# A mixture-of-experts layer behind per-batch adapters: the adapters' B matrix laid out by rank and loaded in two transfers, with some TensorE work in another order

**Profiler page.** The page is one execution under the profiler, slowest core; times in us unless marked ns, Lnnn a source line. Parts: engine busy times, 40 slices in busy tenths (PEclk is TensorE's granted clock), DMA queues, the critical chain, the costliest instruction groups (busy, mean ns, idle before and its releaser), DMA issues.

```text
span 288.6 us, 4958 instructions
## 1 busy us (share of the span) xinstructions
PE 267.6 (93%) x1326; PEld 218.0 (76%) x1326; DVE 131.3 (46%) x293; ACT 125.0 (43%) x236; POOL 113.6 (39%) x93
## 2 busy tenths in 40 slices
PE   8978599999985999999999999999999999999980
PEld 4448488888864778788888888888888888888870
DVE  3483433699974766655323232323333333333310
ACT  5363434465125577464333333343334333434331
POOL 0012123000080446646374545365465555552333
PEclk9997879999996999999999999999999999999998
DMA  6999998999998799555656556565476565565255
GB/s 231 417 361 145 286 404 307 328 422 361 333 376 290 246 403 264 104 117 88 131 93 128 90 110 116 125 99 121 79 141 103 112 112 114 91 128 74 37 75 73
DMA packets 18726, 55.08 MB, mean 191 GB/s; under 512 B 2512, under 2 KB 2528, under 8 KB 18352
## 3 DMA queue, kind: packets, MB, share of 16 engines
q0 software_dynamic: 8848, 21.06, 38.3%
q1 hardware_dynamic: 9856, 33.72, 33.7%
HBM read 39.83 MB, written 22.81 MB: 217 GB/s over the span
## 4 chain that ended last, share of the span: by engine, by line
PE 70%; DMA 12%; DVE 10%; ACT 2%; SPq 2%; issue 2%; POOLq 1%; POOL 0%; ACTq 0%
PE bank L992 18%; PE bank L1049 12%; PE bank L1051 12%; PE bank L1050 12%; PE bank L1033 6%; PE bank L872 4%; DMA b_st<-b_parts 4%; DMA yg<-y_rows,idx_g 3%; PE bank L1040 3%; DVE weights L586 3%; DMA b_raw<-in_b_rows 3%; DMA b_parts<-b_hl 2%; DVE q_val L735 1%; PE bank L859 1%; PE bank L903 1%
## 5 line engine op out<-in xcount | busy, mean ns | idle before, releaser
L838 POOL DMA_INDIRECT out<-scaled,idx_s x39 | 61.9, 1587 | 80.4 <-ACT scaled L539 42.7
L1049 PE MATMUL bank<-weights,yt_hi 128*128 x156 | 65.4, 419 | 0.0
L825 POOL DMA_INDIRECT yg<-y_rows,idx_g x39 | 43.6, 1118 | 52.9 <-issue 44.5
L1051 PE MATMUL bank<-weights,yt_hi 128*128 x156 | 61.6, 395 | 0.0
L1050 PE MATMUL bank<-weights,yt_lo 128*128 x156 | 61.5, 394 | 0.0
L992 PE MATMUL bank<-weights,it_hi 128*128 x160 | 55.0, 387 | 0.8 <-ACT scaled L539 0.8
L586 DVE TENSOR_TENSOR yt_lo<-bank,yt_hi 128x512 fp32r<-128x512 f32 x39 | 27.0, 692 | 57.4 <-ACT yt_hi L558 57.4
L558 ACT CAST yt_hi<-bank 128x512 fp32r<-128x512 f32 x39 | 22.9, 587 | 53.4 <-PE bank L1033 53.4
L553 ACT ACTIVATE inter<-bank 128x256 f32<-128x256 f32 x39 | 15.0, 385 | 53.3 <-PE bank L1051 53.3
L776 DVE TENSOR_TENSOR inter<-inter,bank 128x256 f32<-128x256 f32 x39 | 16.4, 420 | 47.6 <-ACT inter L553 47.6
L992 PEld LDWEIGHTS bank<-weights,it_hi 128*128 128x128 f32 x160 | 29.8, 188 | 7.0 <-issue 1.1
(11 more groups left out here) (145 smaller groups left out, 295.0 us busy)
## 6 DMA issues: line engine op xcount, KB each, us to landing
raw<-in_experts SPq DMA_DIRECT2D x24, 512.0 KB, 9.5
y_rows<-y_sb SPq DMA_DIRECT2D x16, 256.0 KB, 5.2
out<-in_x SPq DMA_DIRECT2D x8, 512.0 KB, 6.3
x_raw<-in_xT SPq DMA_DIRECT2D x7, 512.0 KB, 9.2
y_rows<-in_x SPq DMA_DIRECT2D x2, 1536.0 KB, 9.4
b_st<-b_parts SPq DMA_DIRECT2D x6, 256.0 KB, 8.8
wt_raw<-in_wT SPq DMA_DIRECT2D x4, 256.0 KB, 3.9
w_nat<-in_w SPq DMA_DIRECT2D x1, 1024.0 KB, 7.4
```

The source lines that it names most:

```text
L825: pool.indirect_dma_start(yg[:, s], None, y_rows, bass.IndirectOffsetOnAxis(idx_g[:, t:t + 1], 0)).then_inc(yg_in[s], 16)
L838: pool.indirect_dma_start(out, bass.IndirectOffsetOnAxis(idx_s[:, t:t + 1], 0), scaled[:, s], None, compute_op=ALU.add).then_inc(added[s], 16)
L1049: mm(ps_h[par][:], yt_hi[:, par, k], hi(e_up, k), start=(k == 0), stop=False)
L1051: final = mm(ps_h[par][:], yt_hi[:, par, k], lo(e_up, k), start=False, stop=(k == KD - 1))
```

**Old kernel.**

| what | before |
|---|---|
| median of 3 runs | 290.59 us (290.1 to 292.63) |
| profiled execution's own time | 290.4 us |
| its span | 288.6 us |
| TensorE matmul busy | 267.6 us (93%) |
| VectorE / ScalarE / GpSimd busy | 131.3 / 125.0 / 113.6 us |
| b_st<-b_parts, 6 transfers of 256 KB | 8.8 us median from issue to landing |
| first stage, until the last `delta` | about 85 us |

**Computes.**

```python
H = einsum('btd,od->bto', x, W)                       # 512 x 512
xa = einsum('btd,brd->btr', x, A[adapter_idx])        # rank 16
y = H + einsum('btr,bor->bto', xa, Bm[adapter_idx]) * scalings[adapter_idx]
logits = dot(y, w_gate)                               # 2048 x 8
top_logits, top_idx = top_k(logits, 2)
weights = softmax(top_logits)
# tokens sorted by expert, then for each expert e:
inter = silu(y_e @ wi_0[e]) * (y_e @ wi_1[e])         # 512 -> 256
out = x + sum over the two experts of weights * (inter @ wo[e])
```

**Patch.**

`b_parts` is laid out (part, rank, adapter, column) in DRAM instead of (part, adapter, rank, column), so that one rank's values for all adapters are one run of 16 KB. `b_st` is filled by two transfers, of 64 and 32 partitions, in place of six of 16 partitions. TensorE loads the adapters' numbers into registers one at a time just before `delta` for batches 0 to 3, and in two pairs around `base(3, 1)` for batches 4 to 7, in place of all eight ahead of the gate product. `logits(6)` and `logits(7)` stand before `base(2, 1)` instead of after it. The 32 list products stand in batch 5 instead of batch 6. In the last tile the second half of the down product goes to another PSUM bank, and its wait for ScalarE is gone.

```diff
--- before.py
+++ after.py
@@ -90,7 +90,7 @@
 
 def build(nc, xT, x, wT, w, a_all, b_rows, b_all, experts, consts, late_consts, zeros, out):
     y_rows = nc.dram_tensor("y_rows", (TOKENS, D), F32).ap()
-    b_parts = nc.dram_tensor("b_parts", (2, ADAPTERS, RANK, D), F32).ap()
+    b_parts = nc.dram_tensor("b_parts", (2, RANK, ADAPTERS, D), F32).ap()
 
     start = nc.sbuf_base + (-nc.sbuf_base) % 64
 
@@ -382,14 +382,15 @@
             load_x(3)
             sp.wait_ge(b_lo_done, 1)
             for part in range(2):
-                sp.dma_start(b_parts[part].rearrange("a r n -> (a r) n"), b_hl[:, part].bitcast(F32)).then_inc(b_stored, 16)
+                sp.dma_start(b_parts[part].rearrange("r a n -> a r n"), b_hl[:, part].bitcast(F32)).then_inc(b_stored, 16)
             load_x(4)
             load_x(5)
             sp.wait_ge(b_stored, 32)
             sp.wait_ge(g8_done, 1)
             for part, rows in enumerate((slice(0, 2 * THIRD), slice(2 * THIRD, AROWS))):
-                for g in range(rows.start // RANK, rows.stop // RANK):
-                    sp.dma_start(b_st[g * RANK:(g + 1) * RANK].bitcast(F32), b_parts[part].rearrange("a r n -> r a n")).then_inc(b_in, 16)
+                n = (rows.stop - rows.start) // RANK
+                sp.dma_start(b_st[rows].bitcast(F32).rearrange("p a n -> p (a n)"),
+                             b_parts[part].rearrange("r a n -> r (a n)").unsqueeze(0).to_broadcast([n, RANK, ADAPTERS * D])).then_inc(b_in, 16)
             load_x(6)
             load_x(7)
             load_expert(0)
@@ -534,7 +535,7 @@
 
                         nc.scalar.activation(scaled[:, par, 0:D // 2], ps_o[par][:, 0:D // 2], ACT.Copy, scale=w_tile[:, i])
                         act.wait_ge(t_down, t)
-                        nc.scalar.activation(scaled[:, par, D // 2:D], ps_o[1 - par][:, D // 2:D], ACT.Copy, scale=w_tile[:, i]).then_inc(t_scaled, 1)
+                        nc.scalar.activation(scaled[:, par, D // 2:D], ps_h[1 - par][:, D // 2:D], ACT.Copy, scale=w_tile[:, i]).then_inc(t_scaled, 1)
                     else:
                         nc.scalar.activation(scaled[:, par], ps_o[par][:], ACT.Copy, scale=w_tile[:, i]).then_inc(t_scaled, 1)
 
@@ -887,10 +888,11 @@
             def adapter_of(b):
                 return pe.value_load(adapter_b[0:1, b:b + 1], min_val=0, max_val=ADAPTERS - 1)
 
-            def delta(b, a):
+            def delta(b, a=None):
+                a = adapter_of(b) if a is None else a
                 pe.wait_ge(xa_lo_done, b + 1)
                 if b == 0:
-                    pe.wait_ge(b_in, 16 * 2 * GROUPS)
+                    pe.wait_ge(b_in, 32)
                 rows = b_st[:, bass.ds(a, 1)].rearrange("p a n -> p (a n)")
                 for j in range(2):
                     mm(ps_y[(2 * b + j) % Y_RING][:], xa_st[:, b, j * P:(j + 1) * P], rows, start=False, stop=True).then_inc(y_done, 1)
@@ -929,7 +931,6 @@
                 nc.tensor.transpose(ps_wg[:, c * EXPERTS:(c + 1) * EXPERTS], g8[:, c * P:(c + 1) * P], const(C_EYE, EXPERTS, EXPERTS))
             nc.tensor.transpose(ps_g, g8[:, D:], const(C_EYE, EXPERTS, EXPERTS)).then_inc(w_gate_done, 1)
             base(1, 0, (2, 3))
-            adapter = [adapter_of(b) for b in range(BATCHES)]
             pe.wait_ge(gate_copied, 1)
             for b in range(BATCHES):
                 final = mm(ps_gate[:, b * EXPERTS:(b + 1) * EXPERTS], select[:, b], g_all[:], start=True, stop=True)
@@ -942,39 +943,42 @@
             logits(0)
             first_product(3)
             logits(1)
-            delta(0, adapter[0])
+            delta(0)
             logits(2)
             first_product(4)
             base(1, 1)
             logits(3)
             first_product(5)
-            delta(1, adapter[1])
+            delta(1)
             logits(4)
             first_product(6)
             base(2, 0)
             logits(5)
             first_product(7)
-            base(2, 1)
             logits(6)
             logits(7)
-            delta(2, adapter[2])
+            base(2, 1)
+            delta(2)
             base(3, 0)
             pe.wait_ge(setup_done, 1)
             pe.wait_ge(chosen_done, 1)
             all_chosen = chosen[:].rearrange("p t e -> p (t e)")
             mm(ps_rank, upper[:], all_chosen, start=True, stop=True)
             mm(ps_count, ones[:], all_chosen, start=True, stop=True).then_inc(rank_done, 1)
+
+            late_adapter = [adapter_of(b) for b in (4, 5)]
             base(3, 1)
-            delta(3, adapter[3])
+            late_adapter += [adapter_of(b) for b in (6, 7)]
+            delta(3)
             for b in range(4, BATCHES):
                 base(b, 0)
-                if b == 6:
+                if b == 5:
                     pe.wait_ge(onehots_done, 1)
                     for i in range(ENTRIES):
                         final = mm(ps_list, r_eq[:, i // 2, :, i % 2], q_val[:, i // 2, :, :, i % 2].rearrange("p v t -> p (v t)"), start=(i == 0), stop=(i == ENTRIES - 1))
                     final.then_inc(list_done, 1)
                 base(b, 1)
-                delta(b, adapter[b])
+                delta(b, late_adapter[b - 4])
 
             def split(e):
                 pe.wait_ge(w_lo_done, PAIRS * (e + 1))
@@ -999,10 +1003,8 @@
 
             def last_down(t, par, e):
                 for half in range(2):
-                    if half == 1:
-                        pe.wait_ge(t_scaled, t - 2)
                     for n in range(3 * KM):
-                        final = down_product(ps_o[par ^ half], par, e, n, slice(half * D // 2, (half + 1) * D // 2))
+                        final = down_product((ps_o[par], ps_h[1 - par])[half], par, e, n, slice(half * D // 2, (half + 1) * D // 2))
                     final.then_inc(t_down, 1)
 
             def step(t, par):
```

**Effect.** Slower: a run takes 7.9% more time than it did.

The changed kernel takes 313.15 us (median of 4 runs, 312.25 to 316.77) against 290.35 us for the kernel before in the same comparison: a ratio of 1.079, 95% interval 1.069 to 1.090. It is 7.9% slower, where 284.7 us was forecast. Some executions of a kernel run in a slower state; medians in this document are of all runs, ratios and intervals of the fast runs alone.

A forecast was written before the change was run, and what follows sets the result against it. TensorE was taken to bound most of the span. A gain of 6 us plus 1 of clock, minus 0.6 and about 0.5 of DMA queueing, gave 5.9 us: 284.7 us, range 280.5 to 288.7.

The forecast's parts named there:

- 1.5 MB at some 300 GB/s: Load of b_st before the first delta: estimated at 5 to 6 us, landing near 26 to 28 instead of 32.8.
- the way to the other side: b_st's two large transfers spread badly over engines, landing 3 us later; list wait adds 1: 295 us; over 1% slower 0.08.
- The size of the best case: Ahead of delta(0): earlier b_st landing gains 5 to 6 us, up to 3.4 more if the clock doesn't fall.
- The reading of the 161 GB/s: DMA from 21 to 33 us, fully busy yet slow: six copies each fill 16 partitions from 2 KB pieces.
- The register loads' gap of 1.86 us: TensorE idling at 20.8 us while eight adapter registers are loaded: removed, 1.9 us.
- the half-rate stretch behind it: TensorE at half rate after the register loads, until 26.4 us: removed along with them.
- TensorE came to the first `delta`: TensorE would reach delta(0) near 27 to 28 us; it idled from 29.6 before.
- The new wait for the one-hots of the list products: List products after base(5,0) wait for r_eq: 1.5 to 2 us, mostly hidden by TensorE's later idling for the gathers.
- The product `logits(7)`: Directly after first_product(7), it waits for ScalarE's copy: about 0.6 us given back.
- The wait taken out of the last tile: Last tile: the removed wait didn't bind, as its second half began 0.9 us after ScalarE had finished.

**Why the prediction was wrong.**

The forecast was 284.7 us, a gain of 5.9 us, and the kernel became 22.8 us slower.

**The main cause of the measured outcome.** The two transfers that fill b_st read from a broadcast source, whose outermost dimension is 4 in one and 2 in the other, and they ran on that many of the 16 DMA engines, the second on two of the first one's four. 1.5 MB took 31.1 us from issue to landing; TensorE reached the product that needs them at 27.6 us and stood still until 53.5. While hardly anything else was moving the DMA share was 0.24 and then 0.15, only four of the 96 pieces of 16 KB were in flight at a time, later two, and one engine moved a piece in 611 ns at best (26.8 GB/s). Three runs isolate it. With the old layout, its store and its six loads put back, and the new order of work kept, the kernel took 291.96 us (ratio 1.004, interval 0.999 to 1.010). With the same two transfers of the same pieces read from 64 and 32 different rows, it took 291.33 us (0.996, interval 0.991 to 1.001). With three transfers whose outermost size is 2, two pieces were in flight at a time, the share fell to 0.12, the rate to 53 GB/s, and the product started at 57.7 us. The Trainium skill, "DMA: Bandwidth & Descriptors", in the section on why a DMA increments its semaphore by 16, states the rule: a transfer uses the largest number of engines, up to 16, that divides the sizes of the slowest dimensions of both its sides. These traces agree for 4, 2 and 16.

**The step that failed:** "1.5 MB at some 300 GB/s is an estimated 5 to 6 us, so b_st should land near 26 to 28". The rate assumed that all engines take part. It came from stretches in which other transfers, with 128 partitions outermost, were running; nothing in the trace of before bore on a transfer with 4 outermost. The same mechanism stood in the text as the way to the other side, "spread badly over the engines", priced at 3 us of later landing and 295 us; it measured 20.5 us of later landing. A sum of bytes per engine would have priced most of it: 1 MB over four engines and 0.5 MB over two of the same four put 512 KB on each of those two, 32 pieces of 611 ns or 19.6 us. The records show two chains of about 32 pieces and two of about 16, so the two transfers did share their engines. They took 29.9 us from the first piece to the last, 10 more than the 19.6: while four pieces were in flight one took 1.31 us on average (26 to 38 us), and once two were left 611 ns. Other loads running beside them don't explain that alone, for at 41.5 us, with the DMA share at 0.24, two pieces that started together still took 1.25 us each. The cause of this slowness stays open.

**The size of the best case was also wrong.** With 16 engines and two transfers, b_st landed at 32.0 us, not at 26 to 28. Two terms were mis-sized. The first issue came at 20.9 to 21.5 us in all four kernels that kept the rank layout, against 18.5 with the old one: the store into DRAM, now with 8 adapters outermost, landed after 7.1 us in the changed kernel and 6.3 to 6.6 in the other three, instead of 4.7. The records of its 256 pieces of 2 KB agree with 8 engines by the same rule: most of the time 7 to 9 are in flight, from 15.8 to 21.2 us, where in the kernel before up to 16 and more are, from 15.9 to 18.1. No run changed the store alone. And the load took 8.4 to 10.4 us, at 197 to 267 GB/s in all, not 5 to 6.

**The reading of the 161 GB/s was half right.** It was put down to six copies that "each fill 16 partitions from 2 KB pieces". With whole 16 KB rows in six copies of 16 partitions each, all engines busy, the rate stayed at 112 to 131 GB/s, and a piece took 2018 ns instead of 611: the piece's size is not the cause. With 64 and 32 partitions filled at once a piece took 1235 ns. That points to the narrow destination as the limit, but no run isolates it: the faster load also read from other rows. The Trainium skill, "SBUF — State Buffer", in the section on the DMA port swizzle, says that bandwidth depends on how many of 16 ports the partitions reach; by its table 16 neighbouring partitions reach 4 ports, and a range of 64 reaches 8. The order of the piece times, 2018 ns for 16 partitions and 1235 for 64 and 32 at once, agrees with it.

**What was right.** The register loads' gap of 1.86 us vanished and the half-rate stretch behind it too (granted clock 1.00 from 22 to 27.5 us), and TensorE came to the first `delta` at 27.6 us (27 to 28 was forecast). That this is so close is partly luck: with the new order alone it came at 26.5, and in the changed kernel 1.1 us of idling for a copy of ScalarE stands before. The new wait for the one-hots of the list products is 2.02 us (1.5 to 2 was forecast), and it was mostly hidden, as said: with the new order alone the waits for the gathers fell from 4.5 to 2.1 us. The product `logits(7)` waited 0.22 us for ScalarE, where 0.6 was forecast. The wait taken out of the last tile didn't bind: in that tile TensorE again starts its 12 products after 0.81 us of idle time and runs them without a break. None of this moved the end, because with b_st late what was won ahead of the first `delta` became a longer wait at it: 3.4 us before, 7.5 us with the new order alone.

**The sum.** The first `delta` starts 20.5 us later, and from there to the end it takes 256.9 instead of 255.6 us: 21.8 us of span, 22.8 us in the medians. The 1.3 us are not attributed in full; the new 2.0 us wait for the list's one-hots, with a granted clock of 0.63 in the 4 us after it, is one candidate, though with the new order alone the stretch to the end kept its 255.6 us.

**What to carry to other kernels.**

Before merging transfers, look at the outermost dimension of both sides of each one, broadcasts included: a leading copy dimension of 4 or 2 gave 4 or 2 busy DMA engines, and turned a load of 14 us, from its first issue to its last landing, into one of 32. Look at stores in the same way: 8 outermost in DRAM went with a store of 7.1 us instead of 4.7. A DMA share that settles on a small fraction while one load is awaited (0.24, 0.12) shows it at once. And where an engine waits at one point for one transfer, work saved ahead of that point is worth nothing until the transfer lands sooner: look for what delays its issue as well as its bytes.

**What the runs showed of the hardware.**

- One DMA engine moved a piece of 16 KB into one partition in 611 ns, 26.8 GB/s, with hardly anything else in flight; two engines moved 53 GB/s.
- Two transfers issued 0.6 us apart, with 4 and 2 outermost, used four engines in all and not six (four pieces in flight at a time); three with 2 outermost used two (two chains of 48 pieces).
- Sixteen engines filling 16 neighbouring partitions moved 112 to 131 GB/s with pieces of 16 KB, no more than with 2 KB, while their share reads 0.92 to 1.02: a full DMA share doesn't mean that the engines move what they can.
- After 25.9 us without work TensorE's granted clock was 0.50, and 0.65 over the first 7.5 us of work. A wait of only 2.0 us, for the list's one-hots, was followed by a clock of 0.63 over 4 us in the changed kernel:

```profile
90.00:94.00 4.00, 4.00 (x32) 3.70 (x31) 3.68 (x14) 0.00 (x0) 0.00 (x0) 0.63 0.91 376
```

With the new order alone, the same wait of 2.0 us was followed by a clock of 1.00:

```profile
70.00:74.00 4.00, 4.00 (x38) 3.78 (x36) 3.65 (x15) 0.00 (x0) 0.00 (x0) 1.00 0.92 379
```

So the same wait doesn't always cost the clock; what decides it stays open here.
